# Self-attention on pairs of heads, with GpSimd dividing the probabilities, in a two-layer attention kernel

## The chip, the cores and the metric

The kernel runs on one core of one Trainium2 chip. A core has five engines with queues of their own: TensorE (PE, matmuls; its weight loads are listed as PEld), VectorE (DVE), ScalarE (ACT), GpSimd (POOL) and SyncE (SP, which here only issues DMAs). They wait for each other by semaphores. Matmuls write PSUM, which has eight banks of 128 partitions by 512 fp32 columns; GpSimd works on SBUF only. The metric is the device time of one execution in microseconds (us), as the median of several runs.

## What is computed

The input x is (4, 512, 160). Layer 0 is a cross-attention of x on a context of 77 tokens with 20 heads of 8 columns, with an extra part over the last four tokens. Layer 1 is a transformer block with 20 heads of 64 columns: a self-attention over the 512 rows, a cross-attention on the 77 tokens, and a gated feed-forward. The change concerns the self-attention of layer 1:

```
n = _layer_norm(x, ln1_g, ln1_b)
q = (n @ wq), k = (n @ wk), v = (n @ wv)      # 160 -> 20 heads x 64
sim = einsum('bhid,bhjd->bhij', q, k) * SCALE
attn = softmax(sim, axis=-1)                  # 512 x 512 for each head
out = einsum('bhij,bhjd->bhid', attn, v)
x = x + out @ wo + bo
```

## The kernel before, in words

All engines run a loop over the four batches. In a batch the stages follow each other: layer 0, the values of self-attention (L1109 to L1122), self-attention (L1136 to L1209), its output projection with the layer norm (`out_project` L955, `residual_rows` L628), cross-attention (L1240 to L1277), its projection, and the feed-forward. Each engine's instructions are written out in order by hand, and every hand-over is a semaphore count (`need`).

Rows and columns of the 512 x 512 scores are cut in four tiles of 128 rows (RT = 4). Two heads are a pair; queries and keys are computed for a pair at a time, 128 partitions of which each head has 64. To keep nearly fp32 precision with fp32r matmuls, q and k are split in a high and a low part (`q_hi`, `q_lo`, `k_hi`, `k_lo`), and each product takes three matmuls, into one bank (L1149 to L1151):

```
mm(bank[i], q_hi[:, p % 2, rows], k_hi[:, slot, :], start=True, stop=False)
mm(bank[i], q_hi[:, p % 2, rows], k_lo[:, slot, :], start=False, stop=False)
mm(bank[i], q_lo[:, p % 2, rows], k_hi[:, slot, :], start=False, stop=True)
```

Both heads are in the 128 rows of q. So `k_hi[:, slot]` holds only the slot's head in its 64 rows and zeros in the other 64, and the contraction is over 128 rows.

For head h, and row tile i in bank i (0 to 3): VectorE takes the negated row maximum (L840); ScalarE takes exp with that bias and sums the row on the way (L518); after all four tiles VectorE takes the reciprocal of the sums (L866), divides tiles 0 and 1 (L870), and ScalarE tiles 2 and 3 (L542). One head later TensorE transposes the probabilities, four 128x128 blocks to each key tile c, into bank 4 or 5 (L1169); ScalarE (c = 0, 2, 3) or VectorE (c = 1, L845) copies them to probT; and TensorE multiplies with the values, fp32, 64 output rows, into a half of bank 6 (L1178, "mix"). ScalarE copies bank 6 to attnT after each pair. Queries and keys of the next pair are computed in bank 7 in between (L950 to L953); ScalarE copies q_hi, VectorE makes q_lo (L816), k_hi (L823) and k_lo (L828). GpSimd waits through the stage and then clears a piece of probT (L436).

SyncE waits for the last mix of the batch (L368), loads the weights w2k, w2v and wf2 for the later stages of the batch (L370), and stores the output at its end. The weights that stay in SBUF, w2o (the second output projection) among them, are loaded once before the loop, by `small_loads`, for the last of which VectorE and TensorE wait (L597, L929). VectorE clears several tiles first (L577 to L588) and only then signals `cleared`, for which SyncE waits (L357).

## Time and profile before

| | |
|---|---|
| time, median of 3 runs | 1933.74 us (1930.25 to 1939.94) |
| span of the profiled execution | 1924.5 us |
| median of the runs less that span | 9.2 us |
| busy: TensorE, its weight loads | 1620.6 us (84%), 1029.3 us (53%) |
| busy: VectorE, ScalarE, GpSimd | 1108.1 us (58%), 784.4 us (41%), 72.0 us (4%) |
| mean granted TensorE clock | 0.946 |
| DMA | 26.23 MB, mean 14 GB/s |

The span runs from the first to the last instruction; what a run has beyond it lies before and behind, and no separate time of the profiled execution is recorded but its span. Busy shares are means over stages with different limits. The granted clock is a share of TensorE's full 2.4 GHz.

### The profile page before, as it was taken

The numbers are of one execution on the slowest core, as the hardware profiler recorded it, in microseconds if no ns is written. First come the engines' busy times: TensorE is split into PE (matmuls) and PEld (weight loads), VectorE is DVE, ScalarE is ACT, GpSimd is POOL, SyncE is SP. The second block draws the span as 40 slices with busy tenths as digits, with TensorE's granted clock in tenths as the row PEclk, the third lists the DMA queues.
The fourth block names the chain that finished last, engine by engine and source line by source line (L and its number), as shares of the span: only waits on it lengthen the run. The fifth ranks groups of instructions, "written<-read, shape, count | busy, mean of one in ns | idle before, by whom it ended". The sixth has DMA issues, their size and how long they took to land.

```text
span 1924.5 us, 23506 instructions
## 1 busy us (share of the span) xinstructions
PE 1620.6 (84%) x8024; PEld 1029.3 (53%) x8024; DVE 1108.1 (58%) x2280; ACT 784.4 (41%) x1573; POOL 72.0 (4%) x109
## 2 busy tenths in 40 slices
PE   0887999978787899997778789998867879999786
PEld 0655555555555555555565555554655645555555
DVE  4655556466565556547556556564755556665473
ACT  3223666623122466643212356662312226666241
POOL 1100000000200000000010000000001000000000
PEclk9997999999898899999989899999888989999998
DMA  8000000010000000010000000001000000000100
GB/s 205 1 1 1 1 1 1 2 62 1 17 1 1 1 1 1 1 64 1 1 18 1 1 1 1 1 1 63 1 1 18 1 1 1 1 1 1 64 1 8
DMA packets 18951, 26.23 MB, mean 14 GB/s; under 512 B 4012, under 2 KB 15488, under 8 KB 18816
## 3 DMA queue, kind: packets, MB, share of 16 engines
q1 hardware_dynamic: 16352, 22.89, 4.0%
q10 hardware_dynamic: 2464, 1.63, 0.3%
q8 instruction: 74, 1.21, 0.3%
q14 instruction: 61, 0.50, 0.1%
HBM read 23.20 MB, written 1.31 MB: 13 GB/s over the span
## 4 chain that ended last, share of the span: by engine, by line
PE 76%; DVE 13%; ACT 5%; issue 4%; SPq 1%; DMA 0%; DVEq 0%; ACTq 0%
PE bank L1178 16%; PE bank L1169 8%; PE scores L1149 6%; PE scores L959 5%; PE scores L1151 4%; PE scores L1150 4%; PE bank L1090 3%; PE bank L1098 3%; PE scores L1250 3%; PE bank L1274 2%; PE bank L950 2%; PE bank L1039 2%; PE bank L1028 2%; PE scores L1013 2%; PE bank L951 2%
## 5 line engine op out<-in xcount | busy, mean ns | idle before, releaser
L840 DVE TENSOR_REDUCE nmax<-scores 128x1 f32<-128x512 f32 x320 | 218.7, 690 | 273.6 <-PE scores L1151 271.9
L1178 PE MATMUL bank<-probT,vals 128*64 128x512 f32 x640 | 332.8, 614 | 1.0 <-ACT probT L458 1.0
L518 ACT ACTIVATE prob<-scores,nmax 128x512 f32<-128x512 f32 x320 | 219.0, 686 | 137.3 <-DVE nmax L840 137.3
L458 ACT ACTIVATE probT<-bank 128x512 f32<-128x512 f32 (+1 forms) x280 | 165.8, 592 | 156.9 <-PE bank L1169 155.1
L1169 PEld LDWEIGHTS bank<-ident,prob 128*128 128x128 f32 x1280 | 152.1, 140 | 102.5 <-issue 68.2
L1169 PE MATMUL bank<-ident,prob 128*128 128x128 f32 x1280 | 196.0, 276 | 0.2
L1149 PE MATMUL scores<-k_hi,q_hi 128*128 128x512 f32 x320 | 152.3, 476 | 6.3 <-DVE k_lo L828 6.3
L458 ACT ACTIVATE vals<-bank 73x512 f32<-73x512 f32 (+5 forms) x140 | 59.0, 449 | 227.9 <-PE bank L1122 74.8
L1149 PEld LDWEIGHTS scores<-k_hi,q_hi 128*128 128x128 f32 x320 | 62.2, 194 | 132.9 <-issue 66.4
L1151 PE MATMUL scores<-k_hi,q_lo 128*128 128x512 f32 x320 | 129.6, 405 | 0.0
L1150 PE MATMUL scores<-k_lo,q_hi 128*128 128x512 f32 x320 | 129.4, 404 | 0.0
L458 ACT ACTIVATE attnT<-bank 128x512 f32<-128x512 f32 (+1 forms) x120 | 70.1, 595 | 125.0 <-PE bank L1274 56.0
L1178 PEld LDWEIGHTS bank<-probT,vals 128*64 128x64 f32 x640 | 64.9, 134 | 88.5 <-issue 51.5
L542 ACT ACTIVATE prob<-prob,rinv 128x512 f32<-128x512 f32 x160 | 105.8, 711 | 1.0 <-DVE rinv L866 1.0
L458 ACT ACTIVATE prob<-bank 128x512 f32<-128x512 f32 (+2 forms) x52 | 30.1, 580 | 176.4 <-PE bank L953 91.3
L943 PE MATMUL bank<-ident,prob 128*128 128x128 f32 x96 | 22.5, 320 | 71.3 <-DVE prob L648 71.0
L632 DVE TENSOR_TENSOR resid<-scores,resid 128x160 f32<-128x160 f32 x48 | 15.5, 323 | 115.0 <-PE scores L959 114.9
L1274 PE MATMUL bank<-probT,prob 128*64 128x512 f32 x160 | 49.0, 648 | 36.0 <-ACT probT L458 36.0
L870 DVE TENSOR_SCALAR prob<-prob,rinv 128x512 f32<-128x512 f32 x160 | 70.6, 484 | 2.8
L1151 PEld LDWEIGHTS scores<-k_hi,q_lo 128*128 128x128 f32 x320 | 62.2, 194 | 14.9
L1028 PE MATMUL bank<-ident,prob 128*73 128x128 f32 x320 | 51.3, 310 | 18.0 <-DVE prob L719 12.7
L1150 PEld LDWEIGHTS scores<-k_lo,q_hi 128*128 128x128 f32 x320 | 63.0, 197 | 4.9
(260 smaller groups left out, 2753.1 us busy)
## 6 DMA issues: line engine op xcount, KB each, us to landing
vals<-L_xattn_a_wk SPq DMA_DIRECT2D x4, 1280.0 KB, 5.7
vals<-L_xattn_a_wv SPq DMA_DIRECT2D x4, 1280.0 KB, 9.3
probT<-L_xattn_ff_w SPq DMA_DIRECT2D x4, 400.0 KB, 10.4
xin<-x ACTq DMA_DIRECT2D x4, 320.0 KB
out<-prob SPq DMA_DIRECT2D x4, 320.0 KB, 3.3
wo<-L_xattn_a_wo SPq DMA_DIRECT2D x1, 800.0 KB, 6.7
w2o<-L_xattn_a_wo SPq DMA_DIRECT2D x1, 800.0 KB, 10.2
vals<-L_xattn_a_wv SPq DMA_DIRECT2D x1, 640.0 KB, 4.6
```

The lines of the kernel that those rows point to most:

```text
L458: nc.scalar.activation(out, in_, ACT.Copy, scale=scale).then_inc(done.up(), 1)
L518: nc.scalar.activation(prob[:, h % 2, i * BANK:(i + 1) * BANK], bank[i], ACT.Exp, bias=nmax[:, h % 2, i:i + 1], accum_out=rsum[:, h % 2, i ...
L542: nc.scalar.activation(tile, tile, ACT.Copy, scale=rinv[:, h % 2, i:i + 1])\
L840: nc.vector.tensor_reduce(nmax[:, slot, i:i + 1], bank[i], X, ALU.max, negate=True)\
L959: last = mm(bank[i][:, 0:C], inputs[:, p, i * P:(i + 1) * P], w[:, p, :], start=(p == 0), stop=(p == outputs - 1))
L1028: last = nc.tensor.transpose(bank[4 + n % 2][0:NTX, u * P:(u + 1) * P], d0[i % 2][:, GH * j + u, :], ident[:, :])
L1149: mm(bank[i], q_hi[:, p % 2, rows], k_hi[:, slot, :], start=True, stop=False)
L1150: mm(bank[i], q_hi[:, p % 2, rows], k_lo[:, slot, :], start=False, stop=False)
L1151: mm(bank[i], q_lo[:, p % 2, rows], k_hi[:, slot, :], start=False, stop=True).then_inc(s_mm.up(), 1)
L1169: last = nc.tensor.transpose(bank[4 + c % 2][:, i * P:(i + 1) * P], prob[:, g % 2, i * BANK + c * P:i * BANK + (c + 1) * P], ident[:, :])
L1178: last = mm(bank[6][half, :], vals[:, c, g * D1:(g + 1) * D1], probT[:, c, :], start=(c == 0), stop=(c == RT - 1))
L1274: last = mm(bank[6][hh * D1:(hh + 1) * D1, :], vals2[:, h * D1:(h + 1) * D1], p2T[:, hh, :], start=True, stop=True)
```

## The change

- Scores are computed for a pair of heads at a time. Each matmul contracts over the 64 rows of its head, with q and k cut to that half of the partitions; the heads alternate within each of the three terms. `k_hi` and `k_lo` hold both heads of a pair; the zeros beside them, and their memsets, go.
- Four banks hold two row tiles of two heads, instead of four row tiles of one head. A row tile's banks come free when its exps are done.
- One row maximum covers both heads of a row tile (128 x 2 x 512). The reciprocal is taken one row tile at a time, two sums in it, behind the next row maximum.
- GpSimd does all divisions, eight multiplies of 128x512 per pair, one row tile at a time as its reciprocal comes.
- Head 0's transposed probabilities go through bank 4 and ScalarE, head 1's through bank 5 and VectorE. The mixes alternate between the halves of bank 6's partitions. probT holds two key tiles of two heads. The last mix of a pair comes after the first scores two pairs later.
- k_hi is copied by ScalarE, k_lo made by VectorE in one instruction for both heads; attnT is copied by VectorE.
- A second probability buffer, `prob_odd`, holds the odd pairs (each buffer has two heads). To make room, tiles of other stages are placed inside it (xin, ctxin, vgroup, sem_q, ip_p and others), and so is w2o, which is now loaded in each batch behind wf2; TensorE waits for it ahead of the second output projection. Layer 0's L1039 contracts over 73 rows instead of 128.

The core of the diff, by engine:

```diff
 # SyncE
-        load(w2o[:, :, :], t["L1_xattn_a2_wo"].rearrange("(k p) n -> p k n", p=P))
                     sp.dma_start(dst, t[name].rearrange("(k p) n -> p k n", p=P)).then_inc(w2_in, 16)
+                sp.dma_start(w2o, t["L1_xattn_a2_wo"].rearrange("(k p) n -> p k n", p=P)).then_inc(w2o_in, 16)
 # GpSimd
+                for p in range(PAIRS):
+                    for i in range(RT):
+                        pool.wait_ge(rinv_ready.handle, rinv_ready.at(b, RT * p + i + 1))
+                        pool.sem_inc(turn, 1)
+                        for hh in range(2):
+                            tile = heads_of[p % 2][:, hh, i * BANK:(i + 1) * BANK]
+                            pool.tensor_scalar(tile, tile, rinv[:, p % 2, i, hh:hh + 1], None, ALU.mult)\
+                                .then_inc(pn_ready.up(), 1)
 # ScalarE
+                copy(k_hi[:, 0, :], bank[7], k_mm, 1, k_evac)
+                for p in range(PAIRS + 1):
+                    def exps(i, hh):
+                        if hh == 0:
+                            act.wait_ge(mx_ready.handle, mx_ready.at(b, RT * p + i + 1))
+                        if p >= 2 and i == 0 and hh == 0:
+                            act.wait_ge(p_tr.handle, p_tr.at(b, 2 * RT * (p - 1)))
+                        nc.scalar.activation(heads_of[p % 2][:, hh, i * BANK:(i + 1) * BANK], bank[2 * (i % 2) + hh],
+                                             ACT.Exp, bias=nmax[:, p % 2, i, hh:hh + 1],
+                                             accum_out=rsum[:, p % 2, i, hh:hh + 1]).then_inc(exp_done.up(), 1)
                     def turned(c):
+                        copy(probT[:, 2 * (c % 2), :], bank[4], p_tr, 2 * (RT * (p - 1) + c) + 1, pt_act)
+                    for i in range(RT):
+                        if p < PAIRS:
+                            if i == 2 and p + 1 < PAIRS:
+                                copy(k_hi[:, (p + 1) % 2, :], bank[7], k_mm, p + 2, k_evac)
+                            exps(i, 0)
+                        if i == 0 and p + 1 < PAIRS:
+                            copy(q_hi[:, (p + 1) % 2, :], bank[7], q_mm, p + 2, q_evac, scale=SCALE1)
+                        if p >= 1:
+                            turned(i)
+                        if p < PAIRS:
+                            exps(i, 1)
 # VectorE
-            for z in (w0k, w0kip, w0o, kpair, vgroup, vip, gram):
+            for z in (w0k, w0kip, w0o, kpair, vip, gram):
-            for z in (k_hi, k_lo):
-                nc.vector.memset(z[:, :, :].bitcast(F32), 0.0)
+                def key_rest(p):
+                    need(k_evac, p + 1)
+                    nc.vector.tensor_tensor(k_lo[:, p % 2, :], bank[7], k_hi[:, p % 2, :].bitcast(F32),
+                                            ALU.subtract).then_inc(k_split.up(), 1)
+                for p in range(PAIRS + 2):
+                    g = p - 1
                     def row_max(i):
+                        need(s_mm, RT * p + i + 1)
+                        two = scores[:, 2 * (i % 2):2 * (i % 2) + 2, :]
+                        nc.vector.tensor_reduce(nmax[:, p % 2, i, :], two, X, ALU.max, negate=True)\
                             .then_inc(mx_ready.up(), 1)
                     def turned(c):
+                        need(p_tr, 2 * (RT * g + c) + 2)
+                        nc.vector.tensor_copy(probT[:, 2 * (c % 2) + 1, :], bank[5]).then_inc(pt_dve.up(), 1)
+                    def inverse(p, i):
+                        need(exp_done, 2 * (RT * p + i + 1))
+                        nc.vector.reciprocal(rinv[:, p % 2, i, :], rsum[:, p % 2, i, :]).then_inc(rinv_ready.up(), 1)
+                    for i in range(RT):
+                        if p < PAIRS:
+                            row_max(i)
+                        if 1 <= p and i == 0 and p <= PAIRS:
+                            inverse(g, RT - 1)
+                        if p < PAIRS and i >= 1:
+                            inverse(p, i - 1)
+                        if i == 0 and p >= 2:
+                            need(pv_mm, p - 1)
+                            nc.vector.tensor_copy(attnT[:, p - 2, :], bank[6]).then_inc(at_evac.up(), 1)
+                        if i == 0 and p + 1 < PAIRS:
                             query_rest(p + 1)
+                        if i == 2 and p + 1 < PAIRS:
+                            key_rest(p + 1)
+                        if 1 <= p <= PAIRS:
+                            turned(i)
 # TensorE
+                half = (slice(0, D1), slice(D1, P))
+                def pair_scores(p, i):
+                    if i >= 2:
+                        need(exp_done, 2 * (RT * p + i - 1))
+                    elif p >= 1:
+                        need(exp_done, 2 * (RT * (p - 1) + i + 3))
+                    rows = slice(i * P, (i + 1) * P)
+                    for term, (q, k) in enumerate(((q_hi, k_hi), (q_hi, k_lo), (q_lo, k_hi))):
+                        for hh in range(2):
+                            last = mm(bank[2 * (i % 2) + hh], q[half[hh], p % 2, rows], k[half[hh], p % 2, :],
+                                      start=(term == 0), stop=(term == 2))
+                    last.then_inc(s_mm.up(), 1)
+                def turn_probs(g, c):
+                    if c == 0:
+                        need(pn_ready, 2 * RT * (g + 1))
+                    for hh in range(2):
+                        if RT * g + c >= 1:
+                            need((pt_act, pt_dve)[hh], RT * g + c)
+                        for i in range(RT):
+                            last = nc.tensor.transpose(
+                                bank[4 + hh][:, i * P:(i + 1) * P],
+                                heads_of[g % 2][:, hh, i * BANK + c * P:i * BANK + (c + 1) * P], ident[:, :])
+                        last.then_inc(p_tr.up(), 1)
+                def mix_values(g, c):
+                    if c == 0 and g >= 1:
+                        need(at_evac, g)
+                    need(pt_act, RT * g + c + 1)
+                    need(pt_dve, RT * g + c + 1)
+                    for hh in range(2):
+                        h = 2 * g + hh
+                        last = mm(bank[6][half[hh], :], vals[:, c, h * D1:(h + 1) * D1], probT[:, 2 * (c % 2) + hh, :],
+                                  start=(c == 0), stop=(c == RT - 1))
+                    if c == RT - 1:
+                        last.then_inc(pv_mm.up(), 1)
+                for p in range(PAIRS + 2):
+                    g = p - 1
+                    now, before = p < PAIRS, 1 <= p <= PAIRS
                     if now:
                         need(q_split, p + 1)
+                        need(k_split, p + 1)
+                        pair_scores(p, 0)
+                    if p >= 2:
+                        mix_values(p - 2, RT - 1)
+                    if p + 1 < PAIRS:
+                        queries(p + 1)
                     if before:
+                        turn_probs(g, 0)
                     if now:
+                        pair_scores(p, 1)
                     if before:
+                        mix_values(g, 0)
+                        turn_probs(g, 1)
+                    if now:
+                        pair_scores(p, 2)
+                    if p + 1 < PAIRS:
                         keys(p + 1)
                     if before:
+                        mix_values(g, 1)
+                        turn_probs(g, 2)
                     if now:
+                        pair_scores(p, 3)
                     if before:
+                        mix_values(g, 2)
+                        turn_probs(g, 3)
...
+                pe.wait_ge(w2o_in, b * 16 + 16)
                 out_project(attnT, PAIRS, w2o, w2o_mm, 1, lambda: None)
```

## Rows read from the trace of the kernel before

**Rows 1.** The page, its head: the span.
```profile
span 1924.5 us, 23506 instructions
```

**Rows 2.** The page: chain by engine; L1178's group (busy us, mean ns | idle).
```profile
PE 76%; DVE 13%; ACT 5%; issue 4%; SPq 1%; DMA 0%; DVEq 0%; ACTq 0%
...
L1178 PE MATMUL bank<-probT,vals 128*64 128x512 f32 x640 | 332.8, 614 | 1.0 <-ACT probT L458 1.0
```

**Rows 3.** Windows, second batch: width, busy PE PEld DVE ACT POOL, clock, DMA, GB/s.
```profile
647.00:657.00 10.00, 7.65 (x21) 5.60 (x22) 6.16 (x11) 4.93 (x11) 0.00 (x0) 0.66 0.00 0
657.00:840.00 183.00, 183.00 (x734) 98.13 (x733) 110.00 (x193) 116.48 (x258) 0.00 (x0) 1.00 0.00 1
```

**Rows 4.** Chain in order of time (start us, us, what): the stage's ends.
```profile
647.84 0.76 PE scores L1149
...
851.45 5.71 PE scores L959 x40
```

**Rows 5.** The same chain inside one pair of heads.
```profile
699.84 0.23 PE bank L953
...
701.07 0.43 PE scores L1149
...
701.96 0.44 PE bank L1169 x4
702.40 1.00 PE bank L1178 x2
...
703.99 1.86 PE bank L1178 x4
...
719.94 0.23 PE bank L953
```

**Rows 6.** Timeline (start us, us, engine, line): matmuls on column quarters and halves.
```profile
612.42 1.48 PE L1066 MATMUL scores<-vals,vip 128*32 128x384 f32 x10
...
889.84 1.08 PE L1274 MATMUL bank<-probT,prob 128*64 128x512 f32 x4 [1.19 <-ACT probT L458]
```

**Rows 7.** Timeline, ScalarE: a copy and two exps, back to back.
```profile
798.76 0.59 ACT L458 ACTIVATE probT<-bank 128x512 f32<-128x512 f32 x1
...
799.28 0.69 ACT L518 ACTIVATE prob<-scores,nmax 128x512 f32<-128x512 f32 x1
...
799.96 0.68 ACT L518 ACTIVATE prob<-scores,nmax 128x512 f32<-128x512 f32 x1
```

**Rows 8.** Groups by form, VectorE (busy us, mean ns | idle before).
```profile
L840 DVE TENSOR_REDUCE nmax<-scores 128x1 f32<-128x512 f32 x320 | 218.7, 690 | 273.6 <-PE scores L1151 271.9
...
L870 DVE TENSOR_SCALAR prob<-prob,rinv 128x512 f32<-128x512 f32 x160 | 70.6, 484 | 2.8
...
L845 DVE COPY probT<-bank 128x512 f32<-128x512 f32 x80 | 54.4, 680 | 8.8 <-PE bank L1169 8.8
...
L888 DVE TENSOR_REDUCE mx<-scores 128x8 f32<-128x616 f32 x40 | 32.0, 800 | 31.8 <-PE scores L1250 31.7
...
L866 DVE RECIPROCAL rinv<-rsum 128x4 f32<-128x4 f32 x80 | 14.3, 178 | 32.5 <-ACT prob L518 32.2
```

**Rows 9.** The timeline of GpSimd: select, memset, power.
```profile
2.21 0.20 POOL L389 TENSOR_SCALAR_AFFINE_SELECT head_mask<-head_mask 128x16 f32<-128x16 f32 x1
...
2.64 0.46 POOL L394 TENSOR_SCALAR_AFFINE_SELECT ip_mask<-ip_mask 80x160 f32<-80x160 f32 x1
...
47.93 0.53 POOL L421 MEMSET vals<- 128x512 f32 x1 [42.35 <-DVEq L605]
...
61.08 1.03 POOL L416 TENSOR_TENSOR ip_rn<-ip_n,minus_half 128x4 f32<-128x4 f32 x1 [5.16 <-DVE gram L693]
```

**Rows 10.** Timeline, VectorE before the batches.
```profile
6.08 0.91 DVE L586 MEMSET k_lo<- 128x1024 f32 x1 [0.16 <-issue]
...
46.66 0.51 DVE L600 COPY gain<-gain 32x3 f32<-32x3 f32 x3 [3.92 <-DMA b<-L_xattn_ff_b]
```

**Rows 11.** Window before the batches (last column GB/s).
```profile
30.00:35.00 5.00, 0.00 (x0) 0.00 (x0) 2.95 (x2) 2.75 (x3) 0.00 (x0) 1.00 1.03 273
```

**Rows 12.** DMA issues (KB each, median us to landing).
```profile
w2o<-L_xattn_a_wo SPq DMA_DIRECT2D x1, 800.0 KB, 10.2
```

**Rows 13.** Timeline: the first user of the loads in a batch.
```profile
869.35 4.46 PE L1219 MATMUL bank<-vals,ctxT 128*77 128x512 f32 x12
```

More of the change, by code:

```diff
@@ L143, in build @@
         k_lo = sb("k_lo", [P, 2, BANK], F32R)
[L144 to L149 removed]
+        nmax = sb("nmax", [P, 2, RT, 2])
+        rsum = sb("rsum", [P, 2, RT, 2])
+        rinv = sb("rinv", [P, 2, RT, 2])
+        prob_odd = sb("prob_odd", [P, 2, RT * BANK])
         vip = sb("vip", [P, C])
@@ L1038, in mix0 @@
                         for u in range(GH):
-                            last = mm(outs[g], vgroup[:, g, u, :], p0T[i % 2][:, GH * g + u, :], start=(u == 0),
+                            last = mm(outs[g], vgroup[0:NTX, g, u, :], p0T[i % 2][0:NTX, GH * g + u, :], start=(u == 0),
                                       stop=(u == GH - 1))
@@ L1138, in _ @@
                 queries(0)
                 keys(0)
-                for h in range(H + 1):
-                    g = h - 1
-                    slot, p = h % 2, h // 2
-                    half = slice((g % 2) * D1, (g % 2) * D1 + D1)
-                    def head_scores(i):
-                        if h >= 1:
-                            need(exp_done, RT * (h - 1) + i + 1)
-                        rows = slice(i * P, (i + 1) * P)
-                        mm(bank[i], q_hi[:, p % 2, rows], k_hi[:, slot, :], start=True, stop=False)
-                        mm(bank[i], q_hi[:, p % 2, rows], k_lo[:, slot, :], start=False, stop=False)
-                        mm(bank[i], q_lo[:, p % 2, rows], k_hi[:, slot, :], start=False, stop=True).then_inc(s_mm.up(), 1)
-                    def copied(head, c):
-                        if c == 1:
-                            need(pt_dve, head + 1)
-                        else:
-                            need(pt_act, 3 * head + (0, 0, 1, 2)[c] + 1)
-                    def turn_probs(c):
-                        if c == 0:
-                            need(pn_ready, g + 1)
-                            need(pn_act, 2 * (g + 1))
-                        if c >= 2:
-                            copied(g, c - 2)
-                        elif g >= 1:
-                            copied(g - 1, c + 2)
-                        for i in range(RT):
-                            last = nc.tensor.transpose(
-                                bank[4 + c % 2][:, i * P:(i + 1) * P],
-                                prob[:, g % 2, i * BANK + c * P:i * BANK + (c + 1) * P], ident[:, :])
-                        last.then_inc(p_tr.up(), 1)
-                    def mix_values(c):
-                        if c == 0 and g % 2 == 0 and g >= 2:
-                            need(at_evac, g // 2)
-                        copied(g, c)
-                        last = mm(bank[6][half, :], vals[:, c, g * D1:(g + 1) * D1], probT[:, c, :],
-                                  start=(c == 0), stop=(c == RT - 1))
-                        if c == RT - 1:
-                            last.then_inc(pv_mm.up(), 1)
-                    now, before = h < H, h >= 1
@@ L1206, in _ @@
-                    if slot == 0 and p + 1 < PAIRS:
-                        queries(p + 1)
-                    if before:
-                        mix_values(3)
+                        mix_values(g, 2)
+                        turn_probs(g, 3)
                 def values2():
```

145 lines of the change are left out of this document (28 added, 117 removed).

## The prediction

> **What bounds the kernel now.** I read the page first: the span is 1924.5 us [rows 1], and the chain of waits ends mostly on TensorE, and its largest line, L1178, is a matmul of self-attention [rows 2]. Then the windows: from 657 to 840 us, the steady part of one batch's self-attention, TensorE is busy for 183.00 of 183.00 us at a granted clock of 1.00, ScalarE 116, VectorE 110, GpSimd 0 [rows 3]. So in this stage the order of TensorE's own work is the time. Self-attention, from its first score matmul to the first matmul of the output projection, is 647.84 to 851.45, 203.6 us [rows 4]; four batches of it are 814 us of the span.
>
> The chain inside the stage gives the prices [rows 5]. The same instruction stands at 699.84 and at 719.94: a pair of heads takes 20.1 us. A 512-column fp32r matmul advances the chain by 0.23 us, four transposes by 0.44 (0.11 each), one mix matmul (two records, fp32) by 0.86 where two follow each other (1.86 less the changes, over 2). The first matmul after a mix block costs 0.43 instead of 0.23, and a single mix takes 1.00 instead of 0.86: a change between the full array and half its columns costs 0.14 to 0.20; I take 0.17. Check on the pair: 24 score matmuls x 0.233 = 5.6; 32 transposes x 0.11 = 3.5; 8 mixes x 0.86 = 6.9; 8 matmuls of queries and keys x 0.233 = 1.9; 7 mix blocks give 14 changes, 2.4. Sum 20.3, against 20.1 shown.
>
> **The change, part by part.**
>
> *Mixes on column halves.* Before, all mixes of a head write the same half of the columns, so two of them follow each other. Now head 0 and head 1 alternate. The cross-attention of the kernel before does exactly this with the same shape: L1274 shows four records, two 512-column fp32 matmuls, in 1.08 us, where L1178 takes 1.86 for two in a row; and L1066's five matmuls on column quarters take 1.48 us [rows 6]. Halves run side by side. 8 mixes become 4 x 0.86 = 3.4 us; -3.4 per pair.
>
> *Scores on row halves.* The contraction is only the 64 rows of one head; before, 64 zero rows stood beside them. The count stays 24 per pair, alternating between rows 0-63 and 64-127 into two banks. No row of before shows row halves. Ends: side by side, 12 x 0.233 = 2.8 us; one after the other, 24 x 0.233 = 5.6. The nearest row is the column halves [rows 6], so I take 2.8. Two weight loads must fit beside each 0.233; a transpose has a load of the same width and advances in 0.11 [rows 5], so they just fit.
> The Trainium skill ("TensorEngine Tiling (Array Packing)", Tiling Modes and Performance Considerations) gives up to 2x for a contraction of at most 64, in different banks. No run here shows it yet; it would give the 2.8 as well.
>
> *Mode changes.* In the new order (S0, M3, Q, T0, S1, M0, T1, S2, K, M1, T2, S3, M2, T3; S scores, M mix, T eight transposes) only Q and T0 share a mode: 13 changes x 0.17 = 2.2 us, if row halves change at the price of column halves. TensorE's sum per pair: 2.8 + 3.5 + 3.4 + 1.9 + 2.2 = 13.8 us.
>
> *ScalarE.* Exps advance by 0.68, copies by 0.52 [rows 7]. Per pair 8 exps, 4 probability copies, the query and the new key copy: 5.4 + 3.1 = 8.5 us. The four divisions (L542) and the attnT copy leave it. Under 13.8.
>
> *VectorE.* The row maximum is now one instruction over two heads. A reduce of 512 columns takes 0.69, of 616 0.80 [rows 8], so 1024 take about 0.80 + 408/0.96 ns = 1.22. Per pair 4 x 1.22, 4 reciprocals at 0.18, 4 copies at 0.68, attnT, query rest and key rest at about 0.68: 4.9 + 0.7 + 2.7 + 2.0 = 10.3 us. Under 13.8 too.
>
> *GpSimd.* Eight multiplies of 128x512 in SBUF per pair. It has none before. Its rows [rows 9]: a memset of 128x512 takes 0.53, a lower end; an affine select of 16 columns takes 0.20 and of 160 columns 0.46, so 1.8 ns a column, and 512 give 1.09, the upper end for a streamed read and write. I take 0.85, between: 6.8 us per pair, below 13.8. Its throughput is covered; its latency is not.
> The Trainium skill ("GPSIMD Engine Reference", When to use GPSIMD) advises against elementwise work on this engine where it has two inputs, at roughly twice VectorE's time, and calls one input roughly line-rate. VectorE's own multiply of this tile took 0.48 us [rows 8]; an estimate from the page's first figure is thus 0.97 each, which would make the sum about 9 us longer. The multiply has one tensor input, so the page's second figure speaks for a time nearer the lower end. No row of before shows either.
>
> *The wait that takes the place.* T0 of pair g needs all eight of g's products, and S1 and M0 of the next pair queue behind T0 on TensorE. Let S0 of the next pair start at 0. S0 ends 0.9; M3 of the pair before last waits for VectorE's last probT copy (0.9) and ends 1.95; Q ends 3.1. On VectorE the row maximum of S0 runs from 1.1 to 2.3, and the reciprocal of the last tile of g stands behind it, done at 2.5, though its exps ended at 1.25. GpSimd: 2.5 + 2 x 0.85 + 0.05 = 4.25. TensorE idles from 3.1 to 4.25, 1.15 us per pair. I followed the rest of the pair with the durations above: M0 is ready with the copies, S2 and S3 come after their exps by 1 to 2 us (two score slots instead of four banks), M2 just meets its copies. Period 13.8 + 1.15 = 14.95 us.
>
> *Start and end of the stage.* Pair 0 has nothing to fill in, and the clock starts low (0.66 from 647 to 657 [rows 3]): S0 1.5, row maximum to 2.8, exp, query copy, exp to 4.8, and so on with row maxima ending at 6.05, 7.5 and 9.95, exps at 11.3; T0 of pair 0 at 13.6, as if S0 of pair 1 stood at 9.4. Nine periods: 134.5. The last T0 no longer waits behind a row maximum: 3.2. Then four times transposes 1.0, copy 0.85, mix 1.0 one after the other, 11.4, with nothing to hide them, and the attnT copy 0.8. Sum 159.3 against 203.6: -44.3 per batch, -177 in all.
>
> *Before the batches.* The first batch waits for the last small load, at 46.66, while the queues move 273 GB/s [rows 10, 11]. w2o (800 KB) leaves that set: 2.9 us. The memsets of k_hi, k_lo (0.91 each) and vgroup leave VectorE ahead of the signal for which SyncE holds its loads: together about 2.4 us [rows 10]. Both shift the same queue: -5 us in all. Below: 0 if another load decides.
>
> *w2o per batch.* It is now loaded behind w2k, w2v and wf2 in SyncE's queue. It landed 10.2 us after issue in the crowded start, and the first user of any of these loads is L1219 at 869.35, 18.5 us after the mixes end [rows 12, 13]; w2o is used some 70 us later. Nothing, either way; without that cover up to 10 us a batch. The tiles moved into prob_odd are used in other stages: nothing. Contraction over 73 rows instead of 128 at L1039: same columns, nothing.
>
> Sum: 1924.5 - 177 - 5 = 1742 us of span. The median of the runs is 9.2 us above that span, which lies around it: 1752 us.
>
> **Rivals.**
> A. Row halves do not run side by side. For: no row shows them. Against: column halves do. Price 12 x 0.233 = 2.8 us per pair, 40 pairs: +112, 1864 us.
> B. The ring between the engines binds. With two slots, S, maximum, exp, copy, exp (0.9 + 1.22 + 1.9 and its signals) must close inside two steps, and in-order queues pass any delay on. For: six hand-overs within 1 us of each other in my walk. Against: ScalarE and VectorE have 4 us to spare. A period of 17 us gives 1752 + 2.05 x 36 = 1826.
> C. GpSimd becomes the bound and the kernel slower. Place: the eight multiplies; it decides from 2.5 us each (8 x 2.5 = 20.1). For: its only arithmetic in the trace, the power, took 1.03 us for four columns [rows 9]. Against: memset and select stream. At 3 us: 24 us a pair, about 245 us a batch, +166 - 5: 2095 us.
> D. GpSimd at its ends otherwise: 0.53 gives -0.64 us x 36, 1729; 1.09 gives 1769. This is inside the forecast.
>
> **How the numbers follow.** Forecast 0.70 (own range 1715 to 1800: the ends of D, 0.1 either way per change of mode, 5 us at the start), A 0.12, B 0.12, C 0.04, and 0.02 for something else. The range 1710 to 1866 takes in A and B and leaves out C and the tails. Of this kernel a difference of 0.5% can be told from none. Faster 0.95, within 0.01, slower 0.04.
>
> **What would show it.** A pair repeats at about 15 us; the L1178 successor shows four records in about 1.0 us; six score matmuls in about 0.9 (A: 1.6); GpSimd 0.53 to 1.09 per multiply; a gap of about 1 us before the first transposes of each pair, released by GpSimd; TensorE near 92% busy in the stage; the first transposes of the kernel about 5 us earlier. The prediction is wrong if the pair is above 16.5 us or if the granted clock falls in the steady part.

## The result, and the profile after

The changed kernel takes 1917.58 us (median of 5 runs, 1914.67 to 1920.65), against 1933.74 before (5 runs, 1930.25 to 1939.94): a ratio of 0.992 (95% interval 0.990 to 0.994), 0.8% faster. The forecast was 1752 with a range of 1710 to 1866. The sign was right; nine tenths of the expected gain are missing. The page after, first the span, the busy line, TensorE's clock by slices and the chain by engine (before: [rows 1, 2]), then groups (busy us, mean ns | idle before, releaser):

```profile
span 1915.3 us, 23326 instructions
...
PE 1454.5 (76%) x8024; PEld 933.2 (49%) x8024; DVE 1023.0 (53%) x2037; ACT 636.2 (33%) x1333; POOL 567.3 (30%) x429
...
PEclk9897898789899888998979888998989988898898
...
PE 56%; DVE 15%; issue 11%; POOL 10%; ACT 5%; SPq 2%; DMA 0%; DVEq 0%; POOLq 0%; ACTq 0%
...
L445 POOL TENSOR_SCALAR prob<-prob,rinv 128x512 f32<-128x512 f32 x160 | 247.5, 1564 | 193.5 <-DVE rinv L842 193.5
...
L1159 PE MATMUL bank<-probT,vals 128*64 128x512 f32 x640 | 191.6, 675 | 17.5 <-DVE probT L838 17.5
```

TensorE's busy time fell by 166 us, from 1620.6 to 1454.5; the mixes alone (L1159) from 332.8 [rows 2] to 191.6. The span fell by 9.2. So the work went away as planned and TensorE now waits in its place. GpSimd stands in the chain with 10%, and its multiply takes 1564 ns; the forecast had 850 and an upper end of 1090.

The steady part of the second batch, as windows (width; busy PE, PEld, DVE, ACT, POOL with counts; granted clock; DMA; GB/s). Before, TensorE was busy for all of it at a clock of 1.00 [rows 3]:

```profile
660.00:840.00 180.00, 146.14 (x734) 78.71 (x734) 87.97 (x134) 81.02 (x196) 116.35 (x76) 0.88 0.00 1
```

TensorE idles for 34 of 180 us, at a mean granted clock of 0.88: part of the time at 2.4 GHz, part at the lower level of 1.2. The timeline around one wait (start, us, engine, line, operation, tiles, shapes, what the idle time ended with), GpSimd, VectorE and TensorE:

```profile
769.99 6.18 POOL L445 TENSOR_SCALAR prob<-prob,rinv 128x512 f32<-128x512 f32 x4 [0.94 <-DVE rinv L842]
...
769.63 0.15 DVE L842 RECIPROCAL rinv<-rsum 128x2 f32<-128x2 f32 x1
...
772.61 0.15 DVE L842 RECIPROCAL rinv<-rsum 128x2 f32<-128x2 f32 x1
...
770.47 0.50 PE L1136 MATMUL scores<-k_hi,q_hi 64*128 64x512 f32 x2
...
773.23 0.40 PE L941 MATMUL bank<-n_tail,wq_tail 128*128 128x512 f32 x1
776.23 1.09 PE L1147 MATMUL bank<-ident,prob 128*128 128x128 f32 x8 [2.60 <-POOL prob L445]
```

Two bounds meet here. The reciprocal of row tile 2 is there at 769.8 and four multiplies follow it without a gap, 6.2 us: 776.2. The reciprocal of tile 3 is there at 772.8, and with its own two multiplies (0.2 to start, 3.1) that gives 776.1. The first transposes start at 776.23. TensorE had nothing left at 773.6 and waits 2.60 us, where 1.15 was forecast.

Lines of the same kernel's chain of waits (start, us, what) show what a wait costs besides itself:

```profile
776.23 1.09 PE bank L1147 x8
777.32 0.89 PE scores L1136 x6
...
793.01 1.97 PE bank L1147 x8
```

From 776.23 to 793.01 the pair takes 16.8 us, all at full clock. But the eight transposes at 793.01 take 1.97 us where those at 776.23 take 1.09: after that wait TensorE works at the lower level for a while. It does not follow every wait: of the seven waits of 2.60 or 2.61 us in this stage, five were followed by transposes of 1.75 to 1.97 us, and two (at 721.61 and 776.23) by transposes of 1.09. The nine intervals between first transposes from 664.97 to 829.88 have a mean of 18.3 us: 16.8, plus 1.5 for the clock.

The stage, from the first score matmul to the first of the output projection, is 646.90 to 845.29, 198.4 us (before 203.6 [rows 4]; forecast 159.3). All four stages together: 795.5 us against 815.4, a gain of 19.9. Outside the stages it is 1119.8 us against 1109.1, a loss of 10.7. The difference is the 9.2 us between the spans. The medians are 16.2 us apart; the other 7 us are scatter between executions, of which the profiled one of before was a short one.

### The profile page after: what moved, and what is told of

It reads as the page before. It is cut to its first block, busy times and chain, and to the rows that moved or that the text cites. A ratio compares the mean times of both kernels' runs of the same rounds, so it can differ in the third digit from the quotient of the medians.

```text
span 1915.3 us, 23326 instructions
## 1 busy us (share of the span) xinstructions
PE 1454.5 (76%) x8024; PEld 933.2 (49%) x8024; DVE 1023.0 (53%) x2037; ACT 636.2 (33%) x1333; POOL 567.3 (30%) x429
## 3 DMA queue, kind: packets, MB, share of 16 engines
q8 instruction: 70, 1.15, 0.2%
## 4 chain that ended last, share of the span: by engine, by line
PE 56%; DVE 15%; issue 11%; POOL 10%; ACT 5%; SPq 2%; DMA 0%; DVEq 0%; POOLq 0%; ACTq 0%
PE bank L1147 8%; PE scores L1136 6%; PE bank L1159 5%; POOL prob L445 5%; POOL prob_odd L445 5%; PE scores L947 5%; PE bank L1078 3%; PE scores L1236 3%; PE bank L1086 3%; PE bank L1260 2%; PE bank L1027 2%; PE bank L938 2%; PE bank L1016 2%; PE scores L1001 2%; DVE prob L880 2%
## 5 line engine op out<-in xcount | busy, mean ns | idle before, releaser
L445 POOL TENSOR_SCALAR prob<-prob,rinv 128x512 f32<-128x512 f32 x160 | 247.5, 1564 | 193.5 <-DVE rinv L842 193.5
L445 POOL TENSOR_SCALAR prob_odd<-prob_odd,rinv 128x512 f32<-128x512 f32 x160 | 247.5, 1563 | 117.2 <-DVE rinv L842 117.1
L838 DVE COPY probT<-bank 128x512 f32<-128x512 f32 x160 | 110.7, 692 | 285.6 <-PE bank L1147 285.6
L833 DVE TENSOR_REDUCE nmax<-scores 128x2 f32<-128x1024 f32 x160 | 195.8, 1224 | 55.2 <-PE scores L1136 55.2
L1159 PE MATMUL bank<-probT,vals 128*64 128x512 f32 x640 | 191.6, 675 | 17.5 <-DVE probT L838 17.5
L1147 PE MATMUL bank<-ident,prob 128*128 128x128 f32 x640 | 102.3, 311 | 75.2 <-POOL prob L445 75.2
L1147 PE MATMUL bank<-ident,prob_odd 128*128 128x128 f32 x640 | 106.3, 319 | 57.1 <-POOL prob_odd L445 57.1
L533 ACT ACTIVATE prob_odd<-scores,nmax 128x512 f32<-128x512 f32 x160 | 109.7, 686 | 94.0 <-DVE nmax L833 94.0
L533 ACT ACTIVATE prob<-scores,nmax 128x512 f32<-128x512 f32 x160 | 109.5, 686 | 93.3 <-DVE nmax L833 93.3
L1136 PE MATMUL scores<-k_hi,q_hi 64*128 64x512 f32 x320 | 89.3, 554 | 14.2 <-ACT prob L533 8.2
L1159 PEld LDWEIGHTS bank<-probT,vals 128*64 128x64 f32 x640 | 37.7, 148 | 83.7 <-issue 58.9
L931 PE MATMUL bank<-ident,prob 128*128 128x128 f32 x96 | 22.8, 324 | 72.5 <-DVE prob L648 72.5
```

Of the source, the lines that this page charges most:

```text
L445: pool.tensor_scalar(tile, tile, rinv[:, p % 2, i, hh:hh + 1], None, ALU.mult)\
L533: nc.scalar.activation(heads_of[p % 2][:, hh, i * BANK:(i + 1) * BANK], bank[2 * (i % 2) + hh], ACT.Exp, bias=nmax[:, p % 2, i, hh:hh + 1] ...
L833: nc.vector.tensor_reduce(nmax[:, p % 2, i, :], two, X, ALU.max, negate=True)\
L838: nc.vector.tensor_copy(probT[:, 2 * (c % 2) + 1, :], bank[5]).then_inc(pt_dve.up(), 1)
L1136: last = mm(bank[2 * (i % 2) + hh], q[half[hh], p % 2, rows], k[half[hh], p % 2, :], start=(term == 0), stop=(term == 2))
L1147: last = nc.tensor.transpose(bank[4 + hh][:, i * P:(i + 1) * P], heads_of[g % 2][:, hh, i * BANK + c * P:i * BANK + (c + 1) * P], ident[:, :])
```

## The experiments

Twelve kernels were run, each set with the kernel before on the same chip; the numbers in brackets are the ratio to it, with its 95% interval. The kernel before had a median of 1928.62, 1931.16 and 1931.38 us in the three sets (e1 to e4, e5 to e8, e9 to e12). "Stage" below is the length of the second batch's self-attention.

**e1: no divisions at all.** GpSimd's loop goes; the transposes wait for the reciprocals.

```diff
-                        need(pn_ready, 2 * RT * (g + 1))
+                        need(rinv_ready, RT * (g + 1))
```

> The eight divisions per pair are left out (the output is of undivided probabilities); the transposes wait for the reciprocals instead. Theory L (the last four GpSimd multiplies in series, 6.2 us from the reciprocal of row tile 2, hold the first transposes of each pair, and TensorE's clock falls in the wait): the wait of 2.6 us goes, a pair repeats at about 14.2 us instead of 18.3, 42 us less per batch, about 1750 us, granted clock in the steady part near 1. Theory R (the ring between the engines with two score slots binds): a pair stays at 16.5 us or more, 1850 us or above.

1727.7 us (ratio 0.896, 0.893 to 0.900), stage 151.2. A pair takes 14.3 us, with no wait, where the rival had 16.5 or more. The divisions on GpSimd cost some 185 us of time (the two ratios apart, times 1933.74). The rest of the forecast is near, but not confirmed to the microsecond: without its waits of 1.15 us in 36 pairs it would have been 1711 us, and the kernel without divisions takes 17 us more; a pair had been put at 13.8 us without the wait.

**e2: half the columns.** GpSimd multiplies 256 of the 512 columns of each tile (the other half stays undivided).

```diff
-                            tile = heads_of[p % 2][:, hh, i * BANK:(i + 1) * BANK]
+                            tile = heads_of[p % 2][:, hh, i * BANK:i * BANK + BANK // 2]
```

> GpSimd multiplies 256 of the 512 columns of each tile; the other half stays undivided. If its time goes by the column, a multiply takes about 0.8 us instead of 1.55, four take 3.2, and the transposes of a pair wait no longer: about 14.3 us per pair, 1755 us. If its time is mostly fixed per instruction, it stays near 1.4 us and the kernel near 1900 us. Theory R: 1850 us or above in either case.

1791.6 us (0.928, 0.925 to 0.932), stage 168.0. The expectation missed by 37 us, because the price did:

```profile
L445 POOL TENSOR_SCALAR prob_odd<-prob_odd,rinv 128x256 f32<-128x256 f32 x160 | 146.2, 926 | 160.4 <-DVE rinv L842 160.4
```

926 ns for 256 columns and 1563 for 512: 2.5 ns a column, (1563 - 926)/256, and 0.29 us fixed. In the chain the reciprocal of tile 3 is ready at 720.88 and the first transposes follow two multiplies of 0.94 behind it. The timeline of TensorE, and the window (columns as above):

```profile
722.95 1.09 PE L1147 MATMUL bank<-ident,prob 128*128 128x128 f32 x8 [1.23 <-POOL prob L445]
...
738.36 1.09 PE L1147 MATMUL bank<-ident,prob_odd 128*128 128x128 f32 x8 [1.24 <-POOL prob_odd L445]
```

```profile
660.00:740.00 80.00, 72.60 (x415) 39.29 (x414) 50.82 (x77) 46.80 (x113) 37.76 (x42) 1.00 0.00 1
```

A pair takes 15.4 us with a wait of 1.23, where the forecast had 14.95 and 1.15 for d = 0.85. And the clock stays at 1.00 through waits of this length, once per pair: the forecast's own step was sound for its own d.

**e3: the wait filled.** Twelve 512-column matmuls, whose results are overwritten, stand ahead of the wait (the `need` keeps them from bank 4 until it has been copied). The result of the kernel stays the same; TensorE is busy where it waited.

```diff
+                        if g >= 1:
+                            need(pt_act, RT * g)
+                        for _ in range(12):
+                            mm(bank[4], wq[0][:, 0:P], n_hi[:, :], start=True, stop=True)
                         need(pn_ready, 2 * RT * (g + 1))
```

> Everything of the changed kernel stays; twelve matmuls of 128x512 whose result is overwritten (2.8 us) go into the wait ahead of each pair's first transposes. If the clock that falls in that wait costs what the trace suggests (18.3 us a pair on average against 16.8 where it does not fall): about 16.8 us per pair, 54 us less, 1863 us. If the low clock comes from something else, or costs nothing because GpSimd sets the pace: 1915 us or more.

1863.3 us (0.965, 0.961 to 0.969), stage 185.4. As expected. More work made the kernel 54 us faster than the changed one: TensorE does not wait, and the clock stays up (window, columns as above):

```profile
660.00:800.00 140.00, 139.27 (x767) 80.86 (x766) 82.63 (x125) 75.07 (x185) 104.38 (x68) 1.00 0.00 1
```

From the second interval on a pair takes 16.8 us now. That splits the loss: of the 39.1 us that the stage is longer than forecast, 13 are clock (198.4 - 185.4), and the rest is the wait and what else was mis-sized at full clock.

**e4: VectorE divides row tile 3, GpSimd tiles 0 to 2.** The whole computation. TensorE waits for the products of both.

```diff
+                        if i in (3,):
+                            need(rinv_ready, RT * p + i + 1)
+                            for hh in range(2):
+                                tile = heads_of[p % 2][:, hh, i * BANK:(i + 1) * BANK]
+                                nc.vector.tensor_scalar(tile, tile, rinv[:, p % 2, i, hh:hh + 1], None, ALU.mult)\
+                                    .then_inc(pn_dve.up(), 1)
```

> VectorE divides row tile 3 (two multiplies of 0.44 us behind its reciprocal), GpSimd tiles 0 to 2. Theory L: GpSimd ends tile 2 3.1 us after its reciprocal, before TensorE is ready; tile 3 is ready 0.9 us after its own; the wait shrinks from 2.6 us to 0.3 or less, about 14.4 us a pair, about 1755 us. Theory R: 1850 us or above. If VectorE and GpSimd shut each other out of SBUF, single multiplies of either get longer by up to 1.5 us and the time lies between, about 1800 us.

1757.3 us (0.911, 0.908 to 0.914), stage 160.4. From the chain, one pair to the next:

```profile
709.07 0.26 issue
709.34 1.06 PE bank L1155 x8
...
723.49 0.28 issue
723.77 1.06 PE bank L1155 x8
```

A pair takes 14.43 us, as expected. With three quarters of the multiplies still on GpSimd at 1.57 us each, the wait is 0.3 us: inside the pairs the engine's speed hurt at one place, the last tile before the first transposes.

**e5: reciprocals ahead of the next row maximum.** All divisions on GpSimd again.

```diff
-                        if p < PAIRS:
-                            row_max(i)
                         ...
                         if p < PAIRS and i >= 1:
                             inverse(p, i - 1)
+                        if p < PAIRS:
+                            row_max(i)
```

> All divisions stay on GpSimd; VectorE takes each reciprocal ahead of the next row maximum instead of behind it. Theory L (the first transposes start at the later of: reciprocal of tile 2 plus four multiplies of 1.55 us; reciprocal of tile 3 plus two): both reciprocals come about 1.1 us earlier, the undisturbed pair shrinks from 16.8 to 15.7 us, the wait from 2.6 to 1.5 us, in which the clock should fall less often: 1825 to 1870 us. If the row maximum, now waiting for the exps, sets the pace instead, 1910 us or more.

1838.6 us (0.954, 0.949 to 0.958), stage 179.4 to 182.7. Within the expected range. A pair at full clock takes 15.9 us (708.47 to 724.35): the order in VectorE's queue was worth 0.9 us of wait, and the clock stays at 1.00 from pair to pair through waits of 1.70 us, but two multiplies still follow the last reciprocal (ready at 721.00).

**e6: GpSimd divides tile 3 alone**, tiles 0 to 2 stay undivided; TensorE waits for the two products that are left.

```diff
-                    for i in range(RT):
+                    for i in (RT - 1,):
```

> GpSimd divides only row tile 3 of each pair; tiles 0 to 2 stay undivided. Theory L's second bound alone is left: reciprocal of tile 3 plus two multiplies, 772.76 + 0.2 + 3.1 = 776.1 in the terms of the changed kernel's trace, where its first transposes start at 776.2. So six of eight multiplies taken away should bring nothing: 16.7 us a pair, 1905 to 1920 us. If GpSimd's load or its queue of four is what holds the transposes, the wait goes and the time is below 1800 us.

1892.1 us (0.980, 0.977 to 0.983), stage 192 to 197: 13 us below the low end of what was expected, and still the telling number. Three quarters of GpSimd's work are gone and only 25 us come back, 17 of them in the four stages, mostly ahead of the first transposes. TensorE's wait in each pair is 2.51 us, for 2.60. The chain:

```profile
705.97 0.17 DVE rinv L842
...
706.33 0.03 POOL prob_odd L445
706.36 1.51 issue
707.87 1.57 POOL prob_odd L445
709.44 0.04 issue
709.48 1.97 PE bank L1147 x8
711.45 1.58 PE scores L1136 x6
```

Two multiplies behind the last reciprocal set the start by themselves, and the clock falls as before. So it is latency, not throughput: rival C's mechanism (GpSimd as the bound) is not what happened.

**e7: heads one after the other in the score block** (and no divisions, so that TensorE's time is bare; to be compared with e1).

```diff
-                    for term, (q, k) in enumerate(((q_hi, k_hi), (q_hi, k_lo), (q_lo, k_hi))):
-                        for hh in range(2):
+                    for hh in range(2):
+                        for term, (q, k) in enumerate(((q_hi, k_hi), (q_hi, k_lo), (q_lo, k_hi))):
```

> As the kernel without divisions (1728 us), but each row tile's scores are computed three matmuls for head 0, then three for head 1, instead of alternating. If the two row halves run side by side only when neighbours in the queue use different halves, a score block takes 0.9 + 0.7 = 1.6 us, 2.8 us more per pair, 1728 + 112 = 1840 us. If TensorE is as fast on a 64-row contraction without alternation, 1728 us.

1726.6 us (0.895, 0.892 to 0.898), stage 151.4, the same as e1. The main expectation missed; the alternation of the heads is not needed. The timeline shows the six matmuls of a block:

```profile
712.50 0.50 PE L1127 MATMUL scores<-k_hi,q_hi 64*128 64x512 f32 x2
712.84 0.40 PE L1127 MATMUL scores<-k_lo,q_hi 64*128 64x512 f32 x2
713.07 0.40 PE L1127 MATMUL scores<-k_hi,q_lo 64*128 64x512 f32 x2
713.40 0.50 PE L929 MATMUL bank<-n_hi,wk_hi 128*128 128x512 f32 x1
```

Two of each kind, one per head, run together from 712.50 to 713.40, though in the program all three of head 0 come first. The two row halves work side by side all the same. How the engine comes to start the second head's this early stays open.

**e8: the keys of the next pair behind the mix of key tile 1**, on top of e4, so that no two blocks of full rows and row halves stand next to each other that need not.

```diff
-                    if p + 1 < PAIRS:
-                        keys(p + 1)
                     if before:
                         mix_values(g, 1)
+                    if p + 1 < PAIRS:
+                        keys(p + 1)
```

> As the kernel with row tile 3 divided by VectorE (1757 us), with the key matmuls moved behind the mix of key tile 1, next to the transposes that use the same full-array mode: one change of mode less per pair, 0.15 to 0.2 us, 6 us in all, about 1751 us. If the mode changes do not cost what the chain shows, or the later key copy delays the exps of row tile 2, 1757 us or more.

1780.2 us (0.920, 0.916 to 0.924), 23 above e4 where 6 below were expected: a miss. A pair takes 14.58 us, 0.17 more than in e4 instead of 0.17 less. The change of mode behind the keys is gone, but in the chain the keys end at 712.69, then come ScalarE's k_hi copy (0.61), VectorE's k_lo (0.29 of it) and VectorE's probT copy (0.69), and the next mix waits for that copy, 0.34 us:

```profile
714.78 1.08 PE L1167 MATMUL bank<-probT,vals 128*64 128x512 f32 x4 [0.34 <-DVE probT L839]
```

A step moved by one block on TensorE moved two copies in two other queues onto the path. That is 6 us in the kernel. The rest of the 23 lies elsewhere: in the last 18 us of the second batch's stage the mean clock is 0.81 where e4 has 1.00, and the profiled execution has 13 us more outside the stages, 4 of them before the first batch. Why the clock falls there in e8 and not in e4 stays open.

**e9: a constant factor.** GpSimd's multiply takes 0.5 in place of the column of reciprocals, with the same waits.

```diff
-                            pool.tensor_scalar(tile, tile, rinv[:, p % 2, i, hh:hh + 1], None, ALU.mult)\
+                            pool.tensor_scalar(tile, tile, 0.5, None, ALU.mult)\
```

> GpSimd multiplies the same 320 tiles by the constant 0.5 instead of by the column of reciprocals (the factor is wrong by that; all waits stay as in the changed kernel). Theory L (the 1.55 us of a multiply is its stream, about 2.45 us per 1000 columns and 0.3 us fixed, whatever the factor): 1.5 to 1.6 us each and the changed kernel's time, 1915. Rival P (the factor read from a column of SBUF makes it slow, and a multiply by a constant streams like the memset of 0.53 us or the select of 1.09): 0.55 to 1.1 us each, a wait of 0.5 to 1.7 us less per pair and a time of 1755 to 1830.

```profile
L445 POOL TENSOR_SCALAR prob<-prob 128x512 f32<-128x512 f32 x160 | 235.3, 1492 | 194.1 <-DVE rinv L842 193.3
```

1492 ns, the price of theory L, and 1900.6 us (one run), 15 under its 1915. The factor's column costs 0.07 us; the other 1.49 are the multiply itself. The 17 us of gain fit the smaller d: 4 x 0.07 less wait in each of nine pairs and 8 x 0.07 in the first, 3.1 us a batch, 12 in all, and scatter.

**e10: a tenth of the reload.** 80 KB of w2o's 800 are loaded in each batch (the rest of that projection's weights is left out).

```diff
-                sp.dma_start(w2o, t["L1_xattn_a2_wo"].rearrange("(k p) n -> p k n", p=P)).then_inc(w2o_in, 16)
+                sp.dma_start(w2o[:, 0:1, :], t["L1_xattn_a2_wo"].rearrange("(k p) n -> p k n", p=P)[:, 0:1, :]).then_inc(w2o_in, 16)
```

> The reload of w2o in each batch is cut from 800 KB to its first 80 KB (the rest of the second output projection's weights is left out); all else is the changed kernel. The time outside the four self-attention stages is 10.7 us more in the changed kernel than before. Theory L (that is TensorE's clock, which is lower when the stage ends and comes back in the first microseconds of the cross-attention, and the reload costs nothing): 1915, and outside the stages 1118 to 1121. Rival M (the reload delays the loads ahead of it or the instructions beside it): 1905 to 1908, and 1109 to 1112 outside.

1916.3 us (0.992, 0.989 to 0.995), the time of the changed kernel; outside the stages 1121.3 us. No cost of the reload shows.

**e11 and e12: more of the divisions on VectorE.** The code of e4, with tiles (2, 3), and with all four tiles; TensorE waits for each engine's products.

```diff
-                        if i in (3,):
+                        if i in (0, 1, 2, 3):
```

> VectorE divides row tiles 2 and 3 of each pair, GpSimd tiles 0 and 1. Against the kernel in which VectorE divides tile 3 alone (1757). Theory L (GpSimd's latency is already covered there, and VectorE's sum per pair goes from 10.3 + 1.1 to 10.3 + 2.2 us, still under 14.4, but its two more multiplies stand between the row maximum of tile 3 and the copies of the transposed probabilities): 1757 to 1785. Rival V (the wait of 0.27 us that is left ahead of the first transposes came from GpSimd's third tile and goes): 1740 to 1750.

> VectorE does all divisions of the changed kernel, GpSimd none. Theory L: VectorE's sum per pair is 10.3 + 8 x 0.55 = 14.7 us, at TensorE's own 14.0 to 14.4, and its queue is in order, so row maxima wait behind multiplies: a period of 15 to 16.5, 1780 to 1860. Rival F (VectorE keeps up, since a multiply waits for nothing that it has not passed): 1757, as with tile 3 alone, and GpSimd was not needed for any of it.

e11: 1731.1 us (0.896, 0.892 to 0.899), stage 154.0. e12: 1722.1 us (0.892, 0.889 to 0.895), stage 156.1. Both expectations missed on the good side: for e12 a loss of 25 to 100 us against e4 was expected, and it gained 35. It has the lowest median of the kernels here that do the whole computation, 10.8% below the kernel before, and GpSimd has no part in the divisions (the intervals of e11 and e12 overlap, so which of the two is faster is not shown). It is no slower than e1, which leaves the divisions out (0.896). First its groups, then the steady window:

```profile
L839 DVE TENSOR_SCALAR prob_odd<-prob_odd,rinv 128x512 f32<-128x512 f32 x160 | 70.6, 483 | 2.9
...
660.00:740.00 80.00, 78.07 (x446) 41.79 (x446) 72.28 (x128) 49.91 (x122) 0.00 (x0) 1.00 0.00 1
```

VectorE's multiply takes 0.48 us, a third of GpSimd's, and a pair takes 14.4 us (681.17, 695.50, 709.89). VectorE is busy for 72.28 of 80 us: 13.0 per pair, not the 14.7 of the expectation. Its instructions overlap at their edges; the timeline shows how much:

```profile
693.24 1.22 DVE L825 TENSOR_REDUCE nmax<-scores 128x2 f32<-128x1024 f32 x1
694.38 0.15 DVE L834 RECIPROCAL rinv<-rsum 128x2 f32<-128x2 f32 x1
694.57 0.88 DVE L839 TENSOR_SCALAR prob_odd<-prob_odd,rinv 128x512 f32<-128x512 f32 x2
695.36 0.68 DVE L851 COPY attnT<-bank 128x512 f32<-128x512 f32 x1
696.11 0.69 DVE L808 SCALAR_TENSOR_TENSOR q_lo<-bank,q_hi 128x512 fp32r<-128x512 f32 x1
696.72 0.68 DVE L830 COPY probT<-bank 128x512 f32<-128x512 f32 x1
```

The maximum advances the queue by 1.14, two multiplies by 0.79, q_lo by 0.61 where a copy follows. The expectation had 0.55 for a multiply, as in e4 beside a working GpSimd; alone it advances the queue by 0.4.

## Why the prediction was wrong, step by step

**The step that failed: "I take 0.85, between: 6.8 us per pair".** The mechanism stood in the forecast: T0 waits for GpSimd, 2.5 + 2d + 0.05 behind the first scores. The term d, the time of one multiply, was 1.56 us, not 0.85, and lay outside its own ends of 0.53 and 1.09. Those came from a memset and a 16- to 160-column select [rows 9]: other operations than the one that was priced, and the select's slope of 1.8 ns a column is not the multiply's 2.5. The row that pointed the right way was VectorE's 0.48 for the same tile [rows 8], and a factor of three on it would have had to be within the range. With 1.55 each the forecast's own line gives T0 at 5.65 after the scores; the trace has 776.23 - 770.47 = 5.76.

The Trainium skill ("GPSIMD Engine Reference", Elementwise — side-by-side cycle accounting) has 2.6 cycles per element for this engine and 1.8 in the best case, 768 ns for 512 elements. The first is for two inputs. The measured 2.5 ns a column of an operation with one is above both: at the page's 1.2 GHz they come to an estimate of 2.2 and 1.5 ns. Its rule to use VectorE for elementwise work is what e12 shows, with 0.48 against 1.56 us. The forecast took from the same page that one input is "roughly line-rate"; the trace contradicts that by a factor of three.

**What followed from it, per batch.** (1) The nine intervals from first transposes to first transposes took 164.9 us where the forecast had 133.5. Of these 31 us, 9 x 1.45 = 13 are the longer wait (2.60 less 1.15), 9 x 1.5 = 13.5 the clock, 9 x 0.37 = 3.3 TensorE's own work (16.78 less 2.60, 14.2 us per pair at full clock, against 13.8), and one is the last interval, which the forecast had put 1.05 us under its period (3.2 for 4.25). (2) The first transposes came 18.1 us after the first scores, not 13.6. GpSimd's throughput is the bound there, and there alone, with eight multiplies in a row:

```profile
652.57 12.35 POOL L445 TENSOR_SCALAR prob<-prob,rinv 128x512 f32<-128x512 f32 x8 [24.55 <-DVE rinv L842]
```

5.7 + 12.35 is all of it. (3) Behind the last of them it took 15.4 us, not 12.2: two of four transposes and one mix ran at the lower clock, 1.98, 1.91 and 1.98 us for 1.04, 1.04 and 1.08, 2.7 of the 3.2. Together 31.4 + 4.5 + 3.2 = 39.1, all of the difference between 159.3 and 198.4.

**The clock.** The forecast left it at 1.00 in the steady part and named its fall as a sign of being wrong. That was right for its own wait (e2: 1.23 us per pair and a clock of 1.00; e5 the same at 1.70) and wrong for the 2.60 that came. A mis-sized d thus cost more than its own length; e3 puts the price of the clock at some 54 us of the kernel's time.

**Outside the stages: -5 forecast, +10.7 measured.** Of these, 1.8 lie ahead of the first stage (its first scores are at 182.37 for 180.54) and 8.9 behind the stages, where the forecast had 0. The cross-attention behind the stage runs the same instructions at a lower clock. The window from 20 to 40 us behind the end of the second batch's stage, before and after:

```profile
871.45:891.45 20.00, 14.05 (x66) 10.03 (x65) 12.72 (x32) 5.46 (x10) 0.00 (x0) 0.91 0.00 1
...
865.29:885.29 20.00, 15.23 (x47) 10.28 (x46) 9.62 (x26) 3.36 (x6) 0.00 (x0) 0.67 0.00 0
```

The twelve matmuls of the values of cross-attention, 4.30 us in the chain of before, take 5.99. The batches differ in it, and the time goes along: from the end of a stage to the start of the next it takes 263.6 us before where this window has a clock of 0.91, and 266.8 where it has 0.74; after, 265.2 where it has 0.79 and 268.8 where it has 0.67. So the clock is read as the cause from these rows, and e10 excludes the reload. What decides the clock there stays open: e3, whose clock inside the stage is full, has 1125 us outside. e12 has 1111.1 us outside, but its first batch started late; counted from VectorE's instruction that ends the small loads (next paragraph), the outside is 1062.4 us before, 1073.5 after, 1079.8 in e3, 1072.0 in e10, 1068.1 in e11 and 1062.6 in e12. In e12 nothing of the loss is left.

**"-5 us in all" before the batches gave -0.4 in the profiled execution.** VectorE passes its wait for the last small load at 46.26 instead of 46.66 [rows 10]:

```profile
46.26 0.51 DVE L600 COPY gain<-gain 32x3 f32<-32x3 f32 x3 [1.01 <-DMA b<-L_xattn_ff_b]
```

SyncE issues its first loads 2.8 us earlier, but the queues then move 234 GB/s from 30 to 35 us, not 273 [rows 11], and b is still the last to land. So the 800 KB that left the set and the earlier start bought nothing in this execution. But one execution of each kernel does not settle it: in the traces of e1 to e12, whose work up to this point is the same, the instruction stands anywhere from 40.89 (e5) to 49.34 us (e10). Whether the step was worth 5 us or none, which the forecast had allowed for, is not shown.

**"9.2 us above that span, which lies around it".** What lies around the span is 1.9 us (1917.17 against a span of 1915.3 in the same execution), and 1.7 to 2.9 in all executions of this study; the rest of the 9.2 was the scatter between one run and the median.

**What held.** Six score matmuls take 0.89 to 0.91 us, so row halves run side by side as priced; rival A did not come. The mix block shows four records in 1.01 to 1.08. Thirteen mode changes at 0.17 were nearly enough: TensorE's work came out at 14.2 for 13.8. VectorE was put at 10.3 us per pair and needs less, about 9.5 (13.0 in e12 less eight multiplies at 0.44, half of the 0.88 that two take). Rival B, the ring of engines, does not bind above about 14.4: e1, e4 and e12 repeat a pair in 14.3 to 14.4 us with it. w2o is hidden (e10). The 1752 us that were forecast are within 5 us of e4, where the failed term is taken off the path, but that nearness is luck: differences cancel there, among them a pair of 14.43 us for 14.95, and first transposes at 16.4 (620.06 less 603.62) for 13.6.

## What to carry to other kernels

An operation that has no row on an engine is better bounded by that operation on another engine than by other operations on the engine that is to do it; here it took 3.2 times as long as on the other (1.56 us for 0.48). Work moved to an idle engine is priced twice, its sum against the period and its last piece against whoever waits. If that piece is late, hand it to the fast engine; but ask first whether the fast engine had room for all of it (here it had: 13.0 of 14.4 us). A wait on TensorE is not linear in its length: here 1.2 us (e2) and 1.7 us (e5) once per pair cost only themselves, while 2.6 us cost 1.5 more on average, in clock for the instructions behind it.

## What the runs showed of the hardware that was not expected

- GpSimd's multiply of a 128xN fp32 tile by a column: 0.29 us + 2.5 ns per column (1563 ns for 512, 926 for 256; a line through these two); by a constant 1492 ns.
- VectorE's multiply of the same tile takes 478 to 491 ns with GpSimd idle (e12), and 467 to 957 in e4. Of the 80 there, the 48 that overlap a multiply of GpSimd's take 487 to 957 (median 577), the other 32 take 467 to 471; GpSimd's own take up to 1737 ns with an overlap and up to 1577 without. So the two disturb each other. The lines give minimum, median and maximum of all of one line, first e4, then e12:

```profile
L848 DVE TENSOR_SCALAR prob_odd<-prob_odd,rinv x40: 467/573/957, 207.8 to 1603.6; 128x512 f32<-128x512 f32 x40
```

```profile
L839 DVE TENSOR_SCALAR prob_odd<-prob_odd,rinv x160: 478/485/490, 202.7 to 1581.1; 128x512 f32<-128x512 f32 x160
```

  The Trainium skill ("GPSIMD Engine Reference", Specifications) says that the two engines share their SBUF interfaces, with contention for some VectorE instructions; these rows agree. VectorE's copies from PSUM took nearly the same in both kernels, 692 and 687 ns.
- Twelve matmuls more per pair, with no use for their results, made the kernel 54 us faster (e3), through a granted clock of 1.00 instead of 0.88.
- Two heads' score matmuls on separate row halves run side by side even when the program lists all of one head first (e7).
